# Self-attention in a decoder kernel: one score bank per head, three banks for the maxima, and projections a unit deeper

## The chip, the cores and the metric

The kernel runs on one core of a Trainium2 chip. The metric is the device time of one execution in microseconds (us). The engines are TensorE (PE in the rows, PEld for its weight loads), VectorE (DVE), ScalarE (ACT), GpSimd (POOL) and SyncE (SP, which here only issues DMAs). They run side by side, each in its own program order, and wait for one another through semaphores.

## The reference, cut to what matters

The reference is a decoder of four layers (width 256, batch 2, 1024 positions). The change touches two of its twelve blocks, the self-attentions of layer 0 and layer 3, both with 16 heads of 16:

```python
q, k, v = x @ Wq + bq, x @ Wk + bk, x @ Wv + bv      # layer 0: rotated q and k, no biases
dots = einsum('bhqd,bhkd->bhqk', q, k) * 16 ** -0.5
# layer 0 is causal: of the keys behind a query its sum of weights counts them all,
# but only keys up to the query weigh values
p = softmax(dots, axis=-1)
h = einsum('bhqk,bhkd->bhqd', p, v)
```

The comment on layer 0 is how the kernel treats it: row sums run over all keys, and the mask is applied after the softmax. In layer 3 `h` is half of a gated pair; its other half is another stage.

## The kernel before

`self_attention` is called twice, as `l0a` (`causal_after`, with rotation) and as `l3x_s` (with biases). It has two stretches.

*Projections.* 16 units of 512 positions each project queries or keys of 128 features (`project`, L446). To keep fp32 accuracy in bf16 products, each result is split in three bf16 parts. With rotation, VectorE multiplies by the tables (`split`, L649, L650), GpSimd adds (L415), ScalarE copies the first part (L599), GpSimd subtracts it (L419), ScalarE copies the second part (L606) and VectorE makes the third (`third`, L662). Without rotation ScalarE makes the first part from the bank, VectorE subtracts (L656) and GpSimd makes the third (L422). SyncE saves the parts to memory (`save`, L351) and loads them back as stacks, rows of part products of four heads (`load_stacks`, L366). Parts stand in a ring of `RING = 4`; a unit's first part waits until the save four units back has landed. Between the units stand the value projections (`values`) and, from unit 8 on, five maxima each.

*Slot loop.* A group of four heads (`it`) has two phases, one for each half of the queries, and a phase has `KT = 8` slots, one for each 128 keys: 128 slots in all. A slot has four score matmuls (L497, or L495 where only row sums are wanted, `sums_alone`), the exponential on ScalarE (L634, L630), a mask on GpSimd where the diagonal is met (L434), and, one slot later, the weighing of the values (`weigh`, L530): four heads side by side, each with 32 columns of weights for 16 features and a sum. The maxima for a later phase run in the same slots, four a slot: a matmul into one of two banks (`maximum`, L469) and a reduction on VectorE (L678). They are `LEAD` ahead of the slots. After the 32 maxima of a phase VectorE takes the least and splits it in three parts (`rows`, L685 to L694), TensorE turns them (L479), ScalarE copies (L612) and SyncE places the rows in the stacks (L373), which the scores of the next phase need. At the end of a phase ScalarE copies the output (`take`, L618), TensorE turns it (`turn`, L540) and VectorE divides (`finish`).

The eight banks: four for scores (two heads each, read by one exponential), one for the weighed values, one for turns, two for maxima. Every engine's order is the written order of its block; there is no scheduler.

## Time and profile before

| | us |
|---|---|
| median of three runs (7030.89 to 7102.53) | 7093.48 |
| the profiled execution, its own time | 7065.07 |
| its span, first to last instruction | 7063.2 |
| mean granted TensorE clock | 0.89 |

The span is one execution. A busy time counts every instruction of an engine in a stretch, overlaps included. A timeline row merges instructions that follow closely: `x8` is eight of them, and the second number is from the start of the first to the end of the last. The bracket at its end is how long the engine had been idle before, and who ended that.

### The profile page before, as it was taken

What the parts mean: (1) busy time and instruction counts of PE and PEld (TensorE: products, weight loads), DVE (VectorE), ACT (ScalarE), POOL (GpSimd) and SP (SyncE); (2) the same over time, 40 slices, a digit from 0 to 9 for tenths busy, and PEclk for the clock granted to TensorE, in tenths of its full rate; (3) what the DMA queues carried; (4) which work ended last, traced back from release to release, by engine and by line L of the source; (5) the groups of instructions that cost most, each with busy time, mean ns of one, the idle gap of its engine ahead of it and who ended that gap; (6) DMA issues with size and microseconds to landing.
All of it is one profiled execution on the core that took longest, in us unless ns stands there. A gap on an engine that the chain in (4) does not pass through costs nothing. (4 is left out here: it accounts for less than half of the span.)

```text
span 7063.2 us, 74083 instructions
## 1 busy us (share of the span) xinstructions
PE 5567.9 (79%) x25918; PEld 3422.4 (48%) x25918; DVE 3744.9 (53%) x6466; ACT 2040.3 (29%) x2894; POOL 758.4 (11%) x542
## 2 busy tenths in 40 slices
PE   5787776998772577598777787788776898797999
PEld 2233222665451333385566666666642225454665
DVE  3675685113347669555455555555635875313443
ACT  1465784121621210122222222222213563111000
POOL 2221000001001234102110111111110000001000
PEclk7899898998985899669889998999888998898999
DMA  3120000000000000000000000000003210101110
GB/s 74 31 33 13 5 1 12 18 18 20 6 8 21 12 17 0 9 3 30 0 11 5 5 5 5 5 1 5 4 23 63 32 22 6 39 0 37 54 40 25
DMA packets 89086, 126.54 MB, mean 18 GB/s; under 512 B 11976, under 2 KB 62288, under 8 KB 88536
## 3 DMA queue, kind: packets, MB, share of 16 engines
q1 hardware_dynamic: 88792, 122.62, 7.5%
q8 instruction: 184, 3.01, 0.2%
q14 instruction: 110, 0.90, 0.0%
HBM read 107.52 MB, written 14.68 MB: 17 GB/s over the span
## 5 line engine op out<-in xcount | busy, mean ns | idle before, releaser
L678 DVE TENSOR_REDUCE l0a_negmax<-l0a_ps 128x1 f32<-128x512 f32 x512 | 329.7, 687 | 83.6 <-PE l0a_ps L469 81.6
L678 DVE TENSOR_REDUCE l3x_s_negmax<-l3x_s_ps 128x1 f32<-128x512 f32 x512 | 331.2, 687 | 78.5 <-PE l3x_s_ps L469 78.0
L1080 PE MATMUL l0x_rho<-l0x_z,l0x_sel 128*77 128x512 f32 x616 | 302.2, 614 | 76.2 <-DVE l0x_z L1044 69.3
L1015 ACT ACTIVATE l0x_h<-l0x_feT,l0x_txb 128x1024 f32 x308 | 329.6, 1139 | 22.9 <-DVE l0x_z L1044 22.4
L469 PE MATMUL l0a_ps<-l0a_stack 112*128 112x512 bf16 x512 | 206.8, 409 | 118.5 <-DVE l0a_negmax L678 99.6
L634 ACT ACTIVATE l3x_s_pt<-l3x_s_ps 128x1024 f32<-128x1024 f32 x256 | 248.5, 1021 | 126.7 <-PE l3x_s_ps L497 124.8
L2618 PE MATMUL l3a_p_ps<-l3a_wsb,xT 128*128 128x512 f32 x512 | 242.4, 637 | 49.2 <-issue 41.0
L469 PE MATMUL l3x_s_ps<-l3x_s_stack 112*128 112x512 bf16 x512 | 201.2, 397 | 86.5 <-DVE l3x_s_negmax L678 60.1
L1372 DVE SCALAR_TENSOR_TENSOR x_res<-l0f_e_ps,l0f_wgt,x_res 128x256 f32<-128x256 f32 x128 | 61.9, 484 | 388.9 <-PE l0f_e_ps L1332 388.9
L1320 PE MATMUL l0f_e_ps<-xT,l0f_e_w 128*128 128x512 f32 x512 | 226.4, 596 | 10.8 <-DMA l0f_e_b<-in_l0f_b 10.8
L1320 PE MATMUL l3f_s_ps<-xT,l3f_s_w 128*128 128x512 f32 x512 | 224.0, 599 | 12.6 <-DMA l3f_s_w<-in_l3f_sd 12.6
L1332 PE MATMUL l0f_e_ps<-l0f_e_w,l0f_e_hT 128*128 128x256 f32 x1024 | 225.6, 379 | 0.0
L1080 PEld LDWEIGHTS l0x_rho<-l0x_z,l0x_sel 128*77 128x77 f32 x616 | 79.5, 148 | 297.7 <-DVE l0x_z L1044 208.4
L2184 DVE TENSOR_TENSOR_SCAN l2a_r_M<-l2a_r_dl,l2a_r_kv 128x1024 f32<-128x1024 f32 x64 | 213.7, 3339 | 5.8
L634 ACT ACTIVATE l0a_pt<-l0a_ps 128x1024 f32<-128x1024 f32 x192 | 186.6, 1022 | 100.4 <-PE l0a_ps L497 98.4
L1332 PEld LDWEIGHTS l0f_e_ps<-l0f_e_w,l0f_e_hT 128*128 128x128 f32 x1024 | 194.6, 190 | 38.4 <-issue 13.4
L1044 DVE SCALAR_TENSOR_TENSOR l0x_z<-l0x_h,l0x_w_col,l0x_z 128x1024 f32<-128x1024 f32 x154 | 197.8, 1285 | 12.2 <-issue 0.9
L2829 POOL TENSOR_TENSOR l3a_i_Lm<-l3a_i_LT,l3a_masks 128x512 f32<-128x512 f32 x96 | 124.9, 1301 | 724.2 <-PE l3a_i_ps L2751 369.5
L2618 PEld LDWEIGHTS l3a_p_ps<-l3a_wsb,xT 128*128 128x128 f32 x512 | 104.4, 206 | 183.7 <-issue 181.7
L469 PEld LDWEIGHTS l3x_s_ps<-l3x_s_stack 112*128 112x128 bf16 x512 | 49.6, 97 | 288.9 <-DVE l3x_s_negmax L678 251.3
L1356 ACT ACTIVATE l0f_e_hT<-l0f_e_ps,l0f_e_b 128x512 f32<-128x512 f32 x128 | 88.0, 688 | 351.3 <-PE l0f_e_ps L1320 351.3
L469 PEld LDWEIGHTS l0a_ps<-l0a_stack 112*128 112x128 bf16 x512 | 50.1, 98 | 283.6 <-DVE l0a_negmax L678 245.6
(779 smaller groups left out, 12048.8 us busy)
## 6 DMA issues: line engine op xcount, KB each, us to landing
l0a_stack<-l0a_parts SPq DMA_DIRECT2D x112, 128.0 KB, 7.3
l3x_s_stack<-l3x_s_parts SPq DMA_DIRECT2D x112, 128.0 KB, 7.6
l0f_e_w<-in_l0f_W SPq DMA_DIRECT2D x16, 512.0 KB, 4.6
l3f_e_w<-in_l3f_g SPq DMA_DIRECT2D x8, 1024.0 KB, 5.0
l3f_e_w<-in_l3f_u SPq DMA_DIRECT2D x8, 1024.0 KB, 7.2
l3f_e_w<-in_l3f_d SPq DMA_DIRECT2D x8, 1024.0 KB, 9.9
l0a_parts<-l0a_part SPq DMA_DIRECT2D x16, 384.0 KB, 2.6
l3x_s_parts<-l3x_s_part SPq DMA_DIRECT2D x16, 384.0 KB, 2.6
```

The costliest lines, as they stand in the source:

```text
L469: pe.matmul(ps[:, TOP + i % 2, :], stack[it % 2][0][0:SR - 3, hd, q0:q0 + P], stack[it % 2][1][0:SR - 3, hd, kh * 512:(kh + 1) * 512], sta ...
L634: act.activation(pt[:, n % 4], ps[:, 2 * pr:2 * pr + 2, :], ACT.Exp, scale=DH ** -0.5).then_inc(s["ex"], 1)
L678: dve.tensor_reduce(negmax[:, p % 2, t, hd, kh:kh + 1], ps[:, TOP + i % 2, :], AX.X, ALU.max, negate=True).then_inc(s["mx"], 1)
L1015: last = act.activation(h[:, t % 2, k, :], feT[:, k, bass.ds(bi * S, S)], ACT.Tanh, bias=txb[:, k, bass.ds(bi * S2 + t, 1)])
L1044: dve.scalar_tensor_tensor(out=z[:, t % 2, :], in0=h[:, t % 2, 0, :], scalar=w_col[:, 0:1], in1=z0[:, t % 2, :], op0=ALU.mult, op1=ALU.add ...
L1080: last = pe.matmul(rho[0:S2, hf, :], sel[:, S2 - 1 - t:2 * S2 - 1 - t], z[:, t % 2, hf * 512:(hf + 1) * 512], start=(t == 0), stop=(t == S ...
L1320: last = pe.matmul(ps[:, 2 * (m % 2) + g, :], w1_sb[:, j, g, k, m * P:(m + 1) * P], srcT[:, k, n * 512:(n + 1) * 512], start=(k == 0), sto ...
L1332: last = pe.matmul(ps[:, 4 + t, 0:D], hT[:, u % 2, m, t * P:(t + 1) * P], w2_sb[:, j, m, :], start=(m == 0), stop=(m == MI - 1))
L1356: act.activation(hT[:, u % 2, m, :], ps[:, 2 * (m % 2), :], ACT.Relu, bias=b_sb[:, j, m:m + 1]).then_inc(s["h"], 1)
L2184: dve.tensor_tensor_scan(M[:, u % 2, :], dl[:, k:k + 1].broadcast_to([P, S]), kv[:, u % 2, :], 0.0, ALU.mult, ALU.add).then_inc(s["M"], 1)
L2618: last = pe.matmul(ps[:, t % 4, :], c.xT[:, k, t * P:(t + 1) * P], w_sb[:, k, :], start=(k == 0), stop=(k == KC - 1))
L2829: pool.tensor_tensor(Lm[:, g], LT[:, g], mask((M_J16, M_J32, M_J64)[(n - 6) // 2]), ALU.mult).then_inc(s["lm"], 1)
```

## The change

- The scores have three banks of their own, one head each, and are read by one exponential a head; the maxima have three banks; one is for the weighed values and one for turns. In a slot scores and maxima alternate, and the weighing comes last.
- The least of the maxima stays on VectorE (`least`); its splitting moves to GpSimd (`rows`), after the mask of the third slot of a phase. TensorE's turn of the rows comes a slot earlier, and the maxima run 20 ahead of a phase instead of 12 (`LEAD`).
- v holds 17 columns a head instead of 32. GpSimd no longer clears v, and TensorE and VectorE no longer wait for GpSimd's constants before the first unit.
- The ring of parts has 8 slots, `f` 3. In a unit GpSimd subtracts for the unit before ahead of its sum, VectorE takes the third part two units back. All value projections stand after unit 3.
- A stack is loaded in three pieces: the first half of the queries (a phase earlier, once the scores that used it are done), the keys, the second half of the queries.
- One mask for four heads instead of two for two.

```diff
-    LEAD = MXP + 12
-    RING = 4
+    LEAD = MXP + 20
+    RING = 8
+    FR = 3
...
-        PV, MISC, TOP = 4, 5, 6
+        PV, MISC, TOP = 3, 4, 5
...
-                load_stacks(0)
-                load_stacks(1)
-                for u in range(4, U):
+                load_first_queries(0)
+                load_keys(0)
+                for u in range(4, 8):
+                    save(u)
+                load_first_queries(1)
+                load_keys(1)
+                for u in range(8, U):
                     save(u)
                 place_rows(0)
...
+                for it in range(ITS):
+                    if 2 <= it + 1 < ITS:
+                        load_keys(it + 1)
+                    place_rows(2 * it + 1)
+                    if it + 2 < ITS:
+                        load_first_queries(it + 2)
                     if it + 1 < ITS:
-                        load_stacks(it + 1)
-                    place_rows(2 * it + 1)
+                        place_rows(2 * it + 2)
...
+                pool.memset(v[:, :, :, DH:VW], 1.0)
+                pool.memset(ones_v[:], 0.0)
...
                 for par in range(2):
                     pool.memset(stack[par][1][96:128], 1.0)
                     pool.drain()
-                pool.tensor_copy(ident16[:], c.ident[:])
-                pool.memset(nm_pad[:], 0.0)
-                pool.memset(v[:], 0.0)
-                pool.memset(ones_v[:], 0.0)
-                pool.drain()
-                pool.memset(v[:, :, :, DH:DH + 1], 1.0)
-                pool.memset(ones_v[:, DH:DH + 1], 1.0)
-                pool.drain()
                 pool.sem_inc(s["init"], 1)
...
+                def rows(p):
+                    pool.wait_ge(s["least"], p + 1)
+                    if p >= 2:
+                        pool.wait_ge(s["nm_mm"], p - 1)
+                    least = nm[:, p % 2]
+                    for a in range(3):
+                        row = nm_pad[:, p % 2, :, :, a:a + 1]
+                        last = pool.tensor_copy(row, least)
+                        if a < 2:
+                            pool.drain()
+                            pool.tensor_tensor(least, least, row, ALU.subtract)
+                            pool.drain()
+                    last.then_inc(s["nm"], 1)
...
                         if u >= 1:
...
+                            pool.tensor_tensor(f[:, w % FR], f[:, w % FR], part[:, w % RING, 0], ALU.subtract).then_inc(s["rest"], 1)
+                        if u < U:
...
+                            pool.tensor_tensor(f[:, u % FR], t12[:, u % 2, 0], t12[:, u % 2, 1], ALU.add).then_inc(s["summed"], 1)
...
+                    if u == U - 2:
+                        rows(0)
...
+                        pool.wait_ge(s["ex"], HC * (g + 1))
+                        mk = c.lower[:].rearrange("p (a n) -> p a n", a=1).broadcast_to([P, HC, P])
+                        pool.tensor_tensor(masked[:, g % 2], pt[:, g % 2, :, j * P:(j + 1) * P], mk, ALU.mult).then_inc(s["dg"], 1)
+                    if g % KT == ROWS_AT - 2 and g // KT + 1 < PH:
+                        rows(g // KT + 1)
...
+                    if i % (2 * MXP) == MXP:
+                        pe.wait_ge(stacked_q1[it % 2], 16 * NPROD * (it // 2 + 1))
+                    if i >= 3:
+                        pe.wait_ge(s["mx"], i - 2)
                     q0 = qh * HALF + t * P
-                    pe.matmul(ps[:, TOP + i % 2, :], stack[it % 2][0][0:SR - 3, hd, q0:q0 + P],
+                    pe.matmul(ps[:, TOP + i % 3, :], stack[it % 2][0][0:SR - 3, hd, q0:q0 + P],
...
-                def scores(g, pr):
...
-                    if g >= 1:
-                        pe.wait_ge(s["ex"], 2 * (g - 1) + pr + 1)
-                    if kt == 0 and pr == 0:
+                    if n >= 3:
+                        pe.wait_ge(s["ex"], n - 2)
...
+                    if sums_alone(g):
+                        t = kt - KT // 2
+                        lhs, rhs = sq[0:SR, hd, t * P:(t + 1) * P], sk[0:SR, hd, HALF:S]
+                    else:
+                        lhs, rhs = sk[0:SR, hd, kt * P:(kt + 1) * P], sq[0:SR, hd, qh * HALF:(qh + 1) * HALF]
+                    pe.matmul(ps[:, n % 3, :], lhs, rhs, start=True, stop=True).then_inc(s["sc"], 1)
...
-                pe.wait_ge(s["init"], 1)
+                top = 0
                 for u in range(4):
                     project(u)
-                for w in range(4):
+                for w in range(NT // 2):
...
+                pe.wait_ge(s["init"], 1)
+                pe.wait_ge(s["v_ready"], NT // 2)
...
                     project(u)
-                    if u < 12:
-                        values(u - 4)
-                    for _ in range(5):
-                        if top < LEAD:
+                    while top < LEAD * (u - 7) // (U - 8):
+                        maximum(top)
+                        top += 1
+                rows(0)
+                pe.wait_ge(s[free_of_unit], U)
+                for g in range(SLOTS + 1):
+                    for hd in range(HC):
+                        if g < SLOTS:
+                            scores(g, hd)
+                        if top < MX:
                             maximum(top)
                             top += 1
...
                     if g >= 1:
                         weigh(g - 1)
-                    more(3)
-                    if g % KT == KT - 3 and g // KT + 1 < PH:
+                    if g % KT == ROWS_AT and g // KT + 1 < PH:
                         rows(g // KT + 1)
...
+                first(0)
+                for u in range(U):
+                    if rope:
+                        second(u)
+                    if u + 1 < U:
+                        first(u + 1)
+                    if not rope:
+                        second(u)
```

TensorE, a plain slot of l0a's loop (second half of the queries). Before, from the scores on (L497 scores, L469 maxima, L530 weighing):

```order
L497 MATMUL l0a_ps<-l0a_stack 128x512 [waits l0a_ex]
L497 MATMUL l0a_ps<-l0a_stack 128x512
L469 MATMUL l0a_ps<-l0a_stack 128x512 [waits l0a_mx]
L497 MATMUL l0a_ps<-l0a_stack 128x512 [waits l0a_ex]
L497 MATMUL l0a_ps<-l0a_stack 128x512
L469 MATMUL l0a_ps<-l0a_stack 128x512 [waits l0a_mx] x2
L530 MATMUL l0a_ps<-l0a_pt,l0a_v 32x512 [waits l0a_ex]
L530 MATMUL l0a_ps<-l0a_pt,l0a_v 32x512 x3
L469 MATMUL l0a_ps<-l0a_stack 128x512 [waits l0a_mx]
```

And now (L536 scores, L509 maxima, L566 weighing):

```order
L536 MATMUL l0a_ps<-l0a_stack 128x512 [waits l0a_ex]
L509 MATMUL l0a_ps<-l0a_stack 128x512 [waits l0a_mx]
L536 MATMUL l0a_ps<-l0a_stack 128x512 [waits l0a_ex]
L509 MATMUL l0a_ps<-l0a_stack 128x512 [waits l0a_mx]
L536 MATMUL l0a_ps<-l0a_stack 128x512 [waits l0a_ex]
L509 MATMUL l0a_ps<-l0a_stack 128x512 [waits l0a_mx]
L536 MATMUL l0a_ps<-l0a_stack 128x512 [waits l0a_ex]
L509 MATMUL l0a_ps<-l0a_stack 128x512 [waits l0a_mx]
L566 MATMUL l0a_ps<-l0a_pt,l0a_v 17x512 [waits l0a_ex]
L566 MATMUL l0a_ps<-l0a_pt,l0a_v 17x512 x3
```

The weighing moved behind all four maxima, it has 17 columns instead of 32, and each score matmul waits for an exponential of its own.

GpSimd, the first units of l0a's projections. Before (L415 is the sum, L419 the subtraction):

```order
L415 TENSOR_TENSOR l0a_f<-l0a_t 128x512 [waits l0a_rot] x2
L419 TENSOR_TENSOR l0a_f<-l0a_f,l0a_part 128x512 [waits l0a_p0]
L415 TENSOR_TENSOR l0a_f<-l0a_t 128x512 [waits l0a_p2,l0a_rot]
L419 TENSOR_TENSOR l0a_f<-l0a_f,l0a_part 128x512 [waits l0a_p0]
L415 TENSOR_TENSOR l0a_f<-l0a_t 128x512 [waits l0a_p2,l0a_rot]
```

And now (L457 the sum, L452 the subtraction):

```order
L457 TENSOR_TENSOR l0a_f<-l0a_t 128x512 [waits l0a_rot]
L452 TENSOR_TENSOR l0a_f<-l0a_f,l0a_part 128x512 [waits l0a_p0]
L457 TENSOR_TENSOR l0a_f<-l0a_t 128x512 [waits l0a_rot]
L452 TENSOR_TENSOR l0a_f<-l0a_f,l0a_part 128x512 [waits l0a_p0]
L457 TENSOR_TENSOR l0a_f<-l0a_t 128x512 [waits l0a_rot]
L452 TENSOR_TENSOR l0a_f<-l0a_f,l0a_part 128x512 [waits l0a_p0]
```

The subtraction for a unit moved ahead of the sum for the next.

SyncE, the first saves and loads of l0a. Before (L351 saves, L366 loads):

```order
L351 DMA l0a_parts<-l0a_part 128x3x512 [waits l0a_p2] x4
L366 DMA l0a_stack<-l0a_parts 16x4x1024 [waits l0a_saved3,l0a_saved2,l0a_init,l0a_saved1,l0a_saved0]
L366 DMA l0a_stack<-l0a_parts 16x4x1024 x13
L366 DMA l0a_stack<-l0a_parts 16x4x1024 [waits l0a_saved3,l0a_saved2,l0a_init,l0a_saved1,l0a_saved0]
L366 DMA l0a_stack<-l0a_parts 16x4x1024 x13
L351 DMA l0a_parts<-l0a_part 128x3x512 [waits l0a_p2] x12
```

And now (L355 saves, L363 loads):

```order
L355 DMA l0a_parts<-l0a_part 128x3x512 [waits l0a_p2] x4
L363 DMA l0a_stack<-l0a_parts 16x4x512 [waits l0a_saved2,l0a_saved3,l0a_saved1,l0a_saved0]
L363 DMA l0a_stack<-l0a_parts 16x4x512 x6
L363 DMA l0a_stack<-l0a_parts 16x4x1024 [waits l0a_init]
L363 DMA l0a_stack<-l0a_parts 16x4x1024 x6
L363 DMA l0a_stack<-l0a_parts 16x4x512 x7
L355 DMA l0a_parts<-l0a_part 128x3x512 [waits l0a_p2] x4
L363 DMA l0a_stack<-l0a_parts 16x4x512 [waits l0a_saved2,l0a_saved3,l0a_saved1,l0a_saved0]
L363 DMA l0a_stack<-l0a_parts 16x4x512 x6
```

Saves 4 to 7 moved ahead of the loads for the second group, and the loads came in pieces, the first without waiting for the constants.

## Rows read from the trace of the kernel before

**Rows 1.** Busy time by stretches: engine busy us, granted clock, DMA share, GB/s.

```profile
26.30:222.30 196.00, 107.41 (x241) 48.56 (x242) 65.26 (x106) 21.91 (x34) 53.56 (x40) 0.74 0.25 51
222.30:669.80 447.50, 385.85 (x2764) 139.85 (x2764) 332.39 (x596) 280.25 (x478) 93.38 (x128) 0.96 0.20 26
5268.30:5399.20 130.90, 66.59 (x177) 31.38 (x178) 45.64 (x74) 21.27 (x34) 34.00 (x24) 0.73 0.39 76
5399.20:5835.90 436.70, 393.94 (x2128) 117.01 (x2128) 326.91 (x588) 265.57 (x287) 0.00 (x0) 0.98 0.21 26
```

**Rows 2.** Timeline, both starts: start, us, engine, line, operation, [idle before <-releaser].

```profile
26.25 7.13 POOL L398 MEMSET l0a_stack<- 32x4096 bf16 x2 [24.31 <-POOLq L52]
...
42.37 15.77 PE L446 MATMUL l0a_ps<-xT,l0a_in_w 128*128 128x512 f32 x32 [18.05 <-POOLq L407]
...
5284.36 9.34 PE L446 MATMUL l3x_s_ps<-xT,l3x_in_w 128*128 128x512 f32 x16 [18.02 <-POOLq L407]
```

**Rows 3.** Timeline, the waits for a save, l0a and l3x_s.

```profile
117.10 0.63 ACT L599 ACTIVATE l0a_part<-l0a_f 128x512 bf16<-128x512 f32 x1 [20.23 <-DMA l0a_parts<-l0a_part]
...
5341.28 0.69 ACT L601 ACTIVATE l3x_s_part<-l3x_s_ps,l3x_in_bqk 128x512 bf16<-128x512 f32 x1 [31.83 <-DMA l3x_s_parts<-l3x_s_part]
...
5342.00 0.75 DVE L656 SCALAR_TENSOR_TENSOR l3x_s_f<-l3x_s_ps,l3x_in_bqk,l3x_s_part 128x512 f32<-128x512 f32 x1 [32.29 <-ACT l3x_s_part L601]
```

**Rows 4.** Timeline, a late unit of l0a and the next.

```profile
174.87 5.70 PE L446 MATMUL l0a_ps<-xT,l0a_in_w 128*128 128x512 f32 x8
...
188.18 5.87 PE L446 MATMUL l0a_ps<-xT,l0a_in_w 128*128 128x512 f32 x8
```

**Rows 5.** Timeline, plain slots of l3x_s.

```profile
5566.91 0.60 PE L497 MATMUL l3x_s_ps<-l3x_s_stack 115*128 115x512 bf16 x2
5567.11 2.59 DVE L678 TENSOR_REDUCE l3x_s_negmax<-l3x_s_ps 128x1 f32<-128x512 f32 x4 [0.55 <-PE l3x_s_ps L469]
...
5568.00 0.90 PE L469 MATMUL l3x_s_ps<-l3x_s_stack 112*128 112x512 bf16 x2
...
5568.83 1.07 PE L530 MATMUL l3x_s_ps<-l3x_s_pt,l3x_s_v 128*32 128x512 f32 x8
...
5569.83 0.39 PE L469 MATMUL l3x_s_ps<-l3x_s_stack 112*128 112x512 bf16 x1
```

**Rows 6.** Timeline, four warm units of l0a and a GpSimd sum.

```profile
73.73 13.90 PE L446 MATMUL l0a_ps<-xT,l0a_in_w 128*128 128x512 f32 x32
...
93.84 1.26 POOL L415 TENSOR_TENSOR l0a_f<-l0a_t 128x512 f32<-128x512 f32 x1 [2.66 <-DVE l0a_t L650]
```

**Rows 7.** DMA view of 451 to 466 us: the load of one stack.

```profile
DMA packets 1023, 1.71 MB, mean 114 GB/s; under 512 B 195, under 2 KB 195, under 8 KB 1021
```

**Rows 8.** Timeline, maxima between the projections of l3x_s.

```profile
5370.57 3.07 DVE L678 TENSOR_REDUCE l3x_s_negmax<-l3x_s_ps 128x1 f32<-128x512 f32 x5
5371.30 0.10 PEld L469 LDWEIGHTS l3x_s_ps<-l3x_s_stack 112*128 112x128 bf16 x1 [2.22 <-DVE l3x_s_negmax L678]
```

**Rows 9.** Timeline, end of the projections of l0a.

```profile
216.88 0.60 ACT L612 ACTIVATE l0a_nm_row<-l0a_ps 128x512 bf16<-128x512 f32 x1 [3.01 <-PE l0a_ps L479]
...
222.28 1.01 PE L497 MATMUL l0a_ps<-l0a_stack 115*128 115x512 bf16 x2 [2.67 <-DMA l0a_stack<-l0a_nm_row]
```

**Rows 10.** Instructions that write l0a_ps: duration min/median/max ns.

```profile
L630 ACT ACTIVATE l0a_pt<-l0a_ps x128: 589/597/649, 238.6 to 648.1; 128x512 f32<-128x512 f32 x128
```

**Rows 11.** Timeline, masks, a phase end and a diagonal weighing of l0a.

```profile
439.43 0.73 POOL L434 TENSOR_TENSOR l0a_masked<-l0a_pt,lower 128x256 f32<-128x256 f32 x1
...
443.98 0.10 PEld L469 LDWEIGHTS l0a_ps<-l0a_stack 112*128 112x128 bf16 x1 [3.01 <-DVE l0a_negmax L678]
...
452.58 0.85 PE L530 MATMUL l0a_ps<-l0a_pt,l0a_ones_v 128*32 128x384 f32 x8
...
453.25 0.40 PE L530 MATMUL l0a_ps<-l0a_masked,l0a_v 128*16 128x128 f32 x8
...
453.80 0.39 PE L469 MATMUL l0a_ps<-l0a_stack 112*128 112x512 bf16 x1
```

More of the change, by code:

```diff
@@ L262 @@
 SLOT = 32
+VW = DH + 1
 NC4 = H // HC
@@ L326, in self_attention @@
         stacked = [st.sem(f"stacked{par}") for par in range(2)]
+        stacked_q1 = [st.sem(f"stacked_q1{par}") for par in range(2)]
         rowed = [st.sem(f"rowed{par}") for par in range(2)]
@@ L340, in self_attention @@
         for g in range(SLOTS):
-            masks_before.append(masks_before[-1] + (2 if diagonal(g) is not None else 0))
+            masks_before.append(masks_before[-1] + (1 if diagonal(g) is not None else 0))
             weighed.append(weighed[-1] + (0 if sums_alone(g) else 1))
@@ L591, in _, with first, second @@
             def _(act):
-                for u in range(U + 1):
-                    if u < U:
-                        b, m, which, h = units[u]
-                        act.wait_ge(s["summed"] if rope else s["proj"], u + 1)
-                        if u >= RING:
-                            act.wait_ge(saved[u % RING], 16 * (u // RING))
-                        if rope:
-                            act.activation(part[:, u % RING, 0], f[:, u % 2], ACT.Copy).then_inc(s["p0"], 1)
-                        else:
-                            act.activation(part[:, u % RING, 0], ps[:, u % 4, :], ACT.Identity,
-                                           bias=weights["bqk"][:, which, m:m + 1]).then_inc(s["p0"], 1)
-                    if u >= 1:
-                        w = u - 1
-                        act.wait_ge(s["rest"], w + 1)
-                        act.activation(part[:, w % RING, 1], f[:, w % 2], ACT.Copy).then_inc(s["p1"], 1)
+                def first(u):
+                    b, m, which, h = units[u]
+                    act.wait_ge(s["summed"] if rope else s["proj"], u + 1)
+                    if u >= RING:
+                        act.wait_ge(saved[u % RING], 16 * (u // RING))
+                    if rope:
+                        act.activation(part[:, u % RING, 0], f[:, u % FR], ACT.Copy).then_inc(s["p0"], 1)
+                    else:
+                        act.activation(part[:, u % RING, 0], ps[:, u % 4, :], ACT.Identity,
+                                       bias=weights["bqk"][:, which, m:m + 1]).then_inc(s["p0"], 1)
+                def second(u):
+                    act.wait_ge(s["rest"], u + 1)
+                    act.activation(part[:, u % RING, 1], f[:, u % FR], ACT.Copy).then_inc(s["p1"], 1)
+                first(0)
+                for u in range(U):
+                    if rope:
+                        second(u)
[3 more added lines that the diff above has]
+                        second(u)
                 def copy_rows(p):
@@ L653, in split @@
                         dve.wait_ge(s["p0"], u + 1)
-                        if u >= 2:
-                            dve.wait_ge(s["p2"], u - 1)
-                        dve.scalar_tensor_tensor(out=f[:, u % 2], in0=ps[:, u % 4, :], scalar=weights["bqk"][:, which, m:m + 1],
+                        if u >= FR:
+                            dve.wait_ge(s["p2"], u - FR + 1)
+                        dve.scalar_tensor_tensor(out=f[:, u % FR], in0=ps[:, u % 4, :], scalar=weights["bqk"][:, which, m:m + 1],
                                                  in1=part[:, u % RING, 0], op0=ALU.add, op1=ALU.subtract).then_inc(s["rest"], 1)
@@ L741, in _ @@
                             top += 1
+                    if top == MX and g % KT == ROWS_AT - 2:
+                        least(PH - 1)
+                        top += 1
                     if g % KT == 1 and g >= KT:
```

205 lines of the change are left out of this document (82 added, 123 removed).

## The prediction

> **What bounds the kernel now.** I read the busy time by stretches first, then the timelines of the stretches that the diff touches. The two self-attentions, l0a (causal, with rotation) and l3x_s, take 1211 of the 7065 us. Each is a projection stretch and a slot loop [rows 1]: 196.0 and 447.5 us, 130.9 and 436.7 us. The reader is to see the clock column: 0.74 and 0.73 in the projections, where every engine is idle most of the time, and 0.96 and 0.98 in the loops. So the projections are bound by chains of waits, the loops by something near an engine's rate.
>
> Projections: TensorE first waits 18 us for GpSimd's constants in both stages [rows 2]. ScalarE later waits 20.23 and 31.83 us for a save of parts to land, since the ring has four slots and save 4 stands behind 28 loads on the queue [rows 3]. In l0a a late unit (one projection, five maxima) takes 188.18 - 174.87 = 13.31 us [rows 4]: projection, rotation, sum, split and maxima run one after another, because VectorE takes the third part of unit u-1 only after GpSimd has done the sum of unit u.
>
> Loop: a plain slot takes 2.59 + 0.55 = 3.14 us by VectorE's row [rows 5]. VectorE is idle 0.55 us in it. TensorE waits for a free bank: with two banks the fourth maximum can only come after the weighing, which holds TensorE 1.00 us (5568.83 to 5569.83). Nobody is full, and TensorE is nearest.
>
> **The change, part by part.**
>
> *Start.* TensorE no longer waits for the constants: it begins when GpSimd begins, near 26.3 instead of 42.37, and near 5268.3 instead of 5284.36. What GpSimd still has to clear takes between 7.13 us (the stacks alone) and the 16.1 of now [rows 2]; I take 9, since of v only one column in 17 is still cleared. The first sum then starts near 35.5, behind the projections of units 0 to 3: hidden.
>
> *Units 0 to 7 of l0a.* Four units from a cold clock take 15.8 us [rows 2], four warm ones 13.9 us, so 0.43 us a record [rows 6]. The eight value projections now stand together: 64 records of half the width, 64 x 0.215 = 13.8, with about 1 us of waits 15. GpSimd's chain in the new order (a sum of 1.26 [rows 6], ScalarE's copy of 0.63 [rows 3], a subtraction of the same width) gives at most 3.2 us a unit, under TensorE's 3.5. Stage time 15.8 + 15 + 13.9 = 45; the first load of stacks (1.4 MB, at 1.71 MB in some 13 us [rows 7]) is issued after save 3, near 27, and lands by about 40: hidden. If it were late, the first maximum would wait.
>
> *Units 8 to 15 of l0a.* Each now has 6.5 maxima. VectorE's third part is of a unit finished long before. From projection to projection: 3.5 for the eight records, 0.15 to VectorE, three VectorE operations at 0.6, then reductions every 0.6 (five in 3.07 us [rows 8]). TensorE may issue the last maximum 0.73 us after the start of the reduction three before it (5370.57 to 5371.30 [rows 8]), so 2.5 x 0.6 + 0.73 + 0.22 after the first. Sum 7.9 us. The uncertain term is the clock: the eight records took 5.70 us in the late unit [rows 4] against 3.5 warm [rows 6], so part of them ran at the 1.2 GHz level after TensorE had waited. With 5.70 it is 10.1. I take 8.6, nearer to the warm row, as TensorE's gaps shrink from 5 us to 2. The page "TensorE: Matmul & The Clock Gate" of the Trainium skill (The HAM clock gate) says that the throttled state is the default and that activity releases it; if the remaining gaps counted as idleness, every unit would cost the 10.1, 12 us more in all. Eight units: 69 us.
>
> *End of the projections.* After the last maximum issue: three reductions 1.8, two third parts 1.2, two save issues 1, then the row placement, 5.4 us from the copy to the first score [rows 9], less the 1.3 that the copy and its hand-over take early: 8 us. Sum 45 + 69 + 8 = 122 against 196.0: **74 us**, with bounds 63 (all cold) and 80. The ring's 20.23 us is inside this.
>
> *l3x_s.* 9.3 cold [rows 2], values 14.8, four units 6.9: 31 us. A late unit: four records 1.74, hand-over 0.2, ScalarE 0.69 and VectorE 0.75 [rows 3], then 2.45 as above: 5.8, or 6.95 at the mixed clock; I take 6.2, so 50. End 6. Sum 87 against 130.9: **44 us** (38 to 47), the 31.83 inside it.
>
> *Loop slots.* Scores and maxima alternate over three banks each. TensorE: eight matmuls 0.22 apart (two in 0.60, one alone 0.38 [rows 5]), 0.1 more at the change to the narrow weighing (the second maximum of the pair at 5568.00 begins 0.90 - 0.39 later, at 5568.51, and the weighing 0.32 after it instead of 0.22), 1.00 for it: 2.84. VectorE: 4 x 0.6 = 2.4. ScalarE: four exponentials of 512 at 0.597 [rows 10], 2.39 even unpipelined. Bank check: the fourth maximum needs the first one's reduction, begun 0.43 after that maximum, plus 0.73 = 1.16 us, against 1.3 us of distance: just free. So a plain slot goes from 3.14 to 2.84. A diagonal one weighs for 1.22 us (452.58 to 453.80 [rows 11]): 3.06. GpSimd's one mask over four heads (1.26 us, as its 512-wide sum [rows 6]) ends some 0.7 us before its weighing. Slots with sums alone have no weighing and stay at VectorE's 4 x 0.6 and a little, 2.45.
>
> *Phase ends.* The splitting in three parts sat on VectorE between two reductions and made TensorE wait 3.01 us for a bank, up to the weight load at 443.98 [rows 11]. On GpSimd it has a slot and a half of cover, 4 us. Its 16-wide operations are not in the trace; the five cost between nothing and 0.73 each (its 256-wide mask [rows 11]), 3.6 us: covered at either end. What stays per phase: two groups of four small matmuls 0.9, the wait for the output copy 0.4, VectorE's finish 0.4: 1.7 us. Before it was (436.7 - 117 x 3.14 - 11 x 2.6) / 16 = 2.5, with 2.6 assumed for the eleven slots that have no maxima left.
>
> *Sums of the loops.* l3x_s: 115 x 2.84 + 13 x 2.39 (no maxima left) + 16 x 1.7 = 385 against 436.7: **52 us**. l0a: 64 x 3.06 + 32 x 2.84 + 32 x 2.45 = 365, less 8 for the last slots, plus 27, and 2% for the clock of 0.96: 391 against 447.5: **56 us**. If the phase ends stay as dear as now, 38 and 28; if they vanish, 60 and 70.
>
> *Loads.* First queries are fetched a phase earlier. The keys still start when the old scores are done, but the maxima now run 20 ahead instead of 12, so they are wanted after three slots, not five: about 1 us left of the slot and 3 x 2.84 + 0.9, 10.4 us. In the load now, 1.71 MB had moved 14 us after the first issue [rows 7]; the keys are its first half, 8.3 us. Hidden, with 2 us to spare.
>
> **Sum.** 74 + 44 + 52 + 56 = 226 us. Against the profiled 7065 that is 6839; against the median of 7093, 6867. I say **6860**.
>
> **Rivals.**
> 1. *The loops keep their pace* (chance 0.13): the three-bank margin is only 0.14 us, and each exponential, mask or finish that comes late pushes VectorE's next reduction and with it the fourth maximum past the weighing, as now. For it: a phase now loses 2.5 us to such pushes. Against: VectorE would have to be late in most slots, and it has 0.4 us of idle time in each to catch up. Then 118 us remain: 6965.
> 2. *The keys land late* (0.05): if all 14 us were needed, 3.6 us x 6 groups x 2 stages = 43 us go: 6905.
> 3. *Slower, by the width of the weights* (0.03): v is packed to 17 columns instead of 32. If TensorE then runs the four heads one after another, a weighing costs 8 x 0.43 = 3.4 us, 2.4 more in 224 slots, +540 - 226: about 7400. It decides above 2.0 us a weighing (1.0 + 226/224). Against it: the masked weighing with 16 columns runs beside its neighbours now: eight records inside 0.40 us at 453.25 [rows 11]. The page "TensorEngine Tiling (Array Packing)" (Tiling Modes) gives column tiles of 32 that work independently; by that 17 columns cost what 32 do, and the rows agree for 16.
>
> **How the numbers follow.** Forecast 0.79, rivals 0.13, 0.05, 0.03. The likeliest case by its bounds gains 167 to 257: from 7031 (fastest run) - 257 = 6774 to 7093 - 167 = 6926. The range 6780 to 6950 adds rival 2 and the upper part of the clock's bounds, and leaves out most of rivals 1 and 3. A measurement here can tell about 1%, 71 us. Faster by more: all of the forecast, rival 2 and most of rival 1, 0.94; within 1% only if the loops also lose some 50 us, 0.03; slower 0.03.
>
> **What will show it.** First TensorE instruction of l0a near 26 us, scores from about 148 us (now 222) and in l3x_s from about 5355 less the gain before it; no ScalarE wait for a save; a plain slot of 2.84 us with VectorE idle 0.4; no TensorE wait of over 2 us for the maxima at a phase end; weighing still 1.0 us. Wrong would be: a slot at 3.1, TensorE waiting for stack loads in the loop, or late units above 10 us.

## The result and the profile after

| | us |
|---|---|
| after, median of four runs (6828.26 to 6843.79) | 6841.26 |
| before, median of four runs beside it | 7067.65 |
| ratio, 95% interval | 0.9677 [0.9615, 0.9738] |
| the profiled execution after, its own time (span 6841.5) | 6843.22 |

Forecast: 6860, range 6780 to 6950; about 226 us come off, as the sum had said. In a later session, seven runs of the same kernel against eleven of before gave 0.9756 [0.9731, 0.9782]: 6870.37 against 7032.71, 162 us (the ratio is not that of these two medians). Why the two sessions differ is taken up in the last experiment.

The same four stretches after the change, busy time by stretches (they answer to [rows 1]):

```profile
26.90:150.20 123.30, 94.53 (x248) 43.95 (x249) 68.44 (x109) 21.92 (x34) 52.24 (x44) 0.90 0.32 82
150.20:534.40 384.20, 368.31 (x2760) 130.71 (x2760) 295.77 (x515) 287.74 (x671) 98.94 (x139) 0.98 0.17 30
5088.40:5183.50 95.10, 66.26 (x185) 31.77 (x186) 48.73 (x77) 21.28 (x34) 28.19 (x28) 0.84 0.43 105
5183.50:5563.60 380.10, 369.49 (x2120) 113.11 (x2120) 297.12 (x507) 279.95 (x543) 18.43 (x75) 0.99 0.17 30
```

The projections fell from 196.0 to 123.3 and from 130.9 to 95.1 us, the loops from 447.5 to 384.2 and from 436.7 to 380.1: 228.4 us. The clock column of the projections rose from 0.74 and 0.73 to 0.90 and 0.84.

Timeline of l0a's projections (L484 projects, L509 is a maximum; a `q` behind an engine's name, here and below, is its sequencer, which issues and waits):

```profile
26.93 13.97 PE L484 MATMUL l0a_ps<-xT,l0a_in_w 128*128 128x512 f32 x32 [1.98 <-PEq L52]
...
75.01 0.81 PE L509 MATMUL l0a_ps<-l0a_stack 112*128 112x512 bf16 x3
...
97.94 5.29 PE L484 MATMUL l0a_ps<-xT,l0a_in_w 128*128 128x512 f32 x8
...
103.07 0.81 PE L509 MATMUL l0a_ps<-l0a_stack 112*128 112x512 bf16 x3
...
107.84 3.60 PE L484 MATMUL l0a_ps<-xT,l0a_in_w 128*128 128x512 f32 x8
...
111.27 0.81 PE L509 MATMUL l0a_ps<-l0a_stack 112*128 112x512 bf16 x3
```

TensorE starts with GpSimd. Late units begin their maxima at 103.07 and 111.27, and over all eight they lie 7.6 to 10.0 us apart [rows 4: 13.31]; the eight records took 5.29 us in one and 3.60 in the next. Busy time by stretches over these two sets of records (the granted clock stands third from the end):

```profile
97.94:103.07 5.13, 5.13 (x9) 2.02 (x8) 1.51 (x3) 0.63 (x1) 0.94 (x1) 0.67 0.52 123
107.84:111.27 3.43, 3.43 (x9) 1.43 (x8) 1.51 (x3) 0.63 (x1) 0.34 (x1) 1.00 0.00 0
```

Timeline of l3x_s, ScalarE's first part of unit 4 (L620) and second part of unit 3 (L625), SyncE's loads (L363) and the first maxima:

```profile
5112.85 0.69 ACT L620 ACTIVATE l3x_s_part<-l3x_s_ps,l3x_in_bqk 128x512 bf16<-128x512 f32 x1 [14.32 <-PE l3x_s_ps L484]
...
5113.43 0.62 ACT L625 ACTIVATE l3x_s_part<-l3x_s_f 128x512 bf16<-128x512 f32 x1
...
5117.96 9.71 SPq L363 DMA_DIRECT2D l3x_s_stack<-l3x_s_parts  x21
...
5129.71 3.20 PE L509 MATMUL l3x_s_ps<-l3x_s_stack 112*128 112x512 bf16 x6 [10.04 <-DMA l3x_s_stack<-l3x_s_parts]
```

TensorE stood 10.04 us for the first stack. This wait was not in the forecast, though the trace of the kernel before has one like it (L469 is a maximum there), which neither the rows above nor the prediction name:

```profile
5325.60 1.03 PE L469 MATMUL l3x_s_ps<-l3x_s_stack 112*128 112x512 bf16 x2 [14.68 <-DMA l3x_s_stack<-l3x_s_parts]
```

Timeline of l3x_s's loop (L566 weighing, L704 reductions, L440 GpSimd's first copy of the splitting, L519 the turn):

```profile
5302.06 1.05 PE L566 MATMUL l3x_s_ps<-l3x_s_pt,l3x_s_v 128*17 128x512 f32 x8
...
5303.69 2.48 DVE L704 TENSOR_REDUCE l3x_s_negmax<-l3x_s_ps 128x1 f32<-128x512 f32 x4 [0.35 <-PE l3x_s_ps L509]
...
5304.90 1.05 PE L566 MATMUL l3x_s_ps<-l3x_s_pt,l3x_s_v 128*17 128x512 f32 x8
...
5313.97 0.26 POOL L440 CAST l3x_s_nm_pad<-l3x_s_nm 128x16 bf16<-128x16 f32 x1 [22.04 <-DVE l3x_s_nm L713]
...
5318.15 0.40 PE L519 MATMUL l3x_s_ps<-l3x_s_ident,l3x_s_nm_pad 128*128 128x128 bf16 x4
```

From weighing to weighing 5304.90 - 5302.06 = 2.84 us; VectorE is idle 0.35, and GpSimd begins the splitting 4.2 us before TensorE turns the rows.

### The profile page after: what moved, and what is told of

It reads as the page before. It is cut to its first block and busy times, and to the rows that moved or that the text cites. A ratio compares the mean times of both kernels' runs of the same rounds, so it can differ in the third digit from the quotient of the medians.

```text
span 6841.5 us, 74365 instructions
## 1 busy us (share of the span) xinstructions
PE 5531.7 (81%) x25918; PEld 3420.0 (50%) x25918; DVE 3683.1 (54%) x6306; ACT 2061.7 (30%) x3342; POOL 776.9 (11%) x636
## 3 DMA queue, kind: packets, MB, share of 16 engines
HBM read 107.52 MB, written 14.68 MB: 18 GB/s over the span
## 5 line engine op out<-in xcount | busy, mean ns | idle before, releaser
L704 DVE TENSOR_REDUCE l3x_s_negmax<-l3x_s_ps 128x1 f32<-128x512 f32 x512 | 318.9, 683 | 49.5 <-PE l3x_s_ps L509 49.5
L704 DVE TENSOR_REDUCE l0a_negmax<-l0a_ps 128x1 f32<-128x512 f32 x512 | 316.2, 683 | 42.2 <-PE l0a_ps L509 42.2
L660 ACT ACTIVATE l3x_s_pt<-l3x_s_ps 128x512 f32<-128x512 f32 x512 | 268.5, 603 | 100.2 <-PE l3x_s_ps L536 100.1
L660 ACT ACTIVATE l0a_pt<-l0a_ps 128x512 f32<-128x512 f32 x384 | 202.2, 624 | 82.2 <-PE l0a_ps L536 82.2
L509 PE MATMUL l3x_s_ps<-l3x_s_stack 112*128 112x512 bf16 x512 | 196.0, 388 | 24.3 <-DVE l3x_s_negmax L704 14.3
L509 PE MATMUL l0a_ps<-l0a_stack 112*128 112x512 bf16 x512 | 194.2, 384 | 20.8 <-DVE l0a_negmax L704 20.7
L536 PE MATMUL l0a_ps<-l0a_stack 115*128 115x512 bf16 x512 | 196.3, 391 | 14.4 <-DMA l0a_stack<-l0a_nm_row 6.7
L536 PE MATMUL l3x_s_ps<-l3x_s_stack 115*128 115x512 bf16 x512 | 192.5, 384 | 8.7 <-DMA l3x_s_stack<-l3x_s_nm_row 4.7
```

What stands on the lines that cost most here:

```text
L509: pe.matmul(ps[:, TOP + i % 3, :], stack[it % 2][0][0:SR - 3, hd, q0:q0 + P], stack[it % 2][1][0:SR - 3, hd, kh * 512:(kh + 1) * 512], sta ...
L536: pe.matmul(ps[:, n % 3, :], lhs, rhs, start=True, stop=True).then_inc(s["sc"], 1)
L660: act.activation(pt[:, g % 2, hd], ps[:, n % 3, :], ACT.Exp, scale=DH ** -0.5).then_inc(s["ex"], 1)
L704: dve.tensor_reduce(negmax[:, p % 2, t, hd, kh:kh + 1], ps[:, TOP + i % 3, :], AX.X, ALU.max, negate=True).then_inc(s["mx"], 1)
```

## The experiments

Stretches in us: projections and loop of l0a, projections and loop of l3x_s. The projections run from TensorE's first instruction to the first score, the loop from there to TensorE's last. Each row is one profiled execution.

| kernel | l0a | l0a loop | l3x_s | l3x_s loop |
|---|---|---|---|---|
| changed | 123.3 | 383.4 | 95.0 | 379.3 |
| two banks | 130.2 | 423.7 | 103.2 | 429.7 |
| weighing earlier | 123.6 | 383.4 | 95.0 | 380.0 |
| splitting on VectorE | 125.6 | 393.7 | 101.5 | 390.7 |
| old order in late units | 154.9 | 383.3 | 97.9 | 379.2 |
| ring of 4 | 123.4 | 383.1 | 101.7 | 379.5 |
| start waits | 122.0 | 385.7 | 100.4 | 378.8 |
| save 3 early | 123.1 | 384.4 | 87.9 | 379.2 |
| 32 columns | 126.9 | 384.5 | 98.4 | 380.9 |
| projections between maxima | 100.0 | 383.6 | 72.5 | 378.7 |
| changed, again | 123.5 | 383.6 | 98.2 | 379.4 |

How far one execution differs from the next can be read in the rows that leave a stretch as it was. In l3x_s the projections of the changed kernel, of its second profile, of the kernel with the weighing earlier and of that with the old order in l0a lie between 95.0 and 98.2 us; in l0a the projections that no variant touches agree within 0.5 us, and the loops within 2.6 (l0a) and 0.8 (l3x_s). A difference of 3 us in l3x_s's projections says nothing by itself.

**Two banks for the maxima.**

```diff
-                    if i >= 3:
-                        pe.wait_ge(s["mx"], i - 2)
+                    if i >= 2:
+                        pe.wait_ge(s["mx"], i - 1)
...
-                    pe.matmul(ps[:, TOP + i % 3, :], stack[it % 2][0][0:SR - 3, hd, q0:q0 + P],
+                    pe.matmul(ps[:, TOP + i % 2, :], stack[it % 2][0][0:SR - 3, hd, q0:q0 + P],
...
-                    dve.tensor_reduce(negmax[:, p % 2, t, hd, kh:kh + 1], ps[:, TOP + i % 3, :], AX.X, ALU.max,
+                    dve.tensor_reduce(negmax[:, p % 2, t, hd, kh:kh + 1], ps[:, TOP + i % 2, :], AX.X, ALU.max,
```

> The changed kernel with two banks for the maxima instead of three, everything else as changed. Theory (the third bank is what shortens a slot): the fourth maximum of a slot must then wait for the reduction of the second, begun 1.25 us into the slot, plus 0.73, so it is issued at 1.98 instead of 1.54 and the weighing 0.44 later; a plain slot goes from 2.84 to about 3.3 us, the loop of l3x_s from 380 to about 430, that of l0a from 384 to about 425 (96 of its slots have a weighing). Late units of the projections get some 0.6 us longer each, 5 us a stage. Rival (the order of a slot and the score banks of one head do it, two banks would be enough): a plain slot within 0.05 of 2.84 and the loops within 5 us.

A slot of its timeline:

```profile
5439.51 1.05 PE L566 MATMUL l3x_s_ps<-l3x_s_pt,l3x_s_v 128*17 128x512 f32 x8
...
5441.14 2.48 DVE L704 TENSOR_REDUCE l3x_s_negmax<-l3x_s_ps 128x1 f32<-128x512 f32 x4 [0.81 <-PE l3x_s_ps L509]
5441.16 0.38 PE L509 MATMUL l3x_s_ps<-l3x_s_stack 112*128 112x512 bf16 x1
...
5441.89 0.39 PE L509 MATMUL l3x_s_ps<-l3x_s_stack 112*128 112x512 bf16 x1
...
5442.81 1.05 PE L566 MATMUL l3x_s_ps<-l3x_s_pt,l3x_s_v 128*17 128x512 f32 x8
```

From weighing to weighing 3.30 us: the third maximum, at 5441.89, comes 0.73 us after the second (5441.16), not 0.44, and waits for the reduction that began at 5441.14 (0.75 later). So the waiting begins one maximum earlier than in the theory, at the same price for the slot. Both loops grew by what the third bank was to be worth, 40 and 50 us.

**Weighing ahead of the last maximum.**

```diff
-                        if top < MX:
+                        if top < MX and hd < HC - 1:
                             maximum(top)
...
                         weigh(g - 1)
+                    if top < MX:
+                        maximum(top)
+                        top += 1
```

> The changed kernel with the weighing put back ahead of the last maximum of a slot, as it was before; banks and all else as changed. Theory (banks decide, the place of the weighing does not): with three banks the last maximum is issued right behind the weighing and its reduction still ends in time; a plain slot stays within 0.05 us of 2.84 and both loops within 5 us of 380 and 384. Rival (it matters that the weighing stands last): the last maximum comes 1.0 us later to VectorE, a slot goes to 3.0 or 3.1 and a loop grows by 20 us or more.

Nothing moved: with three banks the weighing's place does not matter.

**Splitting on VectorE.**

```diff
+                    for a in range(3):
+                        row = nm_pad[:, p % 2, :, :, a:a + 1]
+                        last = dve.tensor_copy(row, least_of)
...
-                    if u == U - 2:
-                        rows(0)
...
-                    if g % KT == ROWS_AT - 2 and g // KT + 1 < PH:
-                        rows(g // KT + 1)
```

> The changed kernel with the splitting of the least maxima back on VectorE, right behind the least, five small operations and their drains; the place where TensorE turns the rows stays. Theory (VectorE is the one that a phase end makes late): five operations at some 0.2 to 0.3 us put the following reductions 1.3 to 1.8 us back, a slot has 0.36 us to catch up, so each of 15 phase ends costs TensorE about 1.3 us: both loops grow by some 20 us, to about 400 and 404. Rival (three banks and VectorE's spare time absorb it): both loops within 4 us of 380 and 384.

The loops grew by 10 and 11 us, between the two: the five operations took some 1.2 us on VectorE and cost TensorE 10.3 / 15 = 0.7 us a phase end. That VectorE's spare time absorbs the rest is the likely reading, not a measured one.

**The old order in the late units.**

```diff
-                    third(u - 2)
+                    third(u - 1)
...
+                        for part_of in ((1, 0) if u > 8 else (0, 1)):
```

> The changed kernel with the old order of GpSimd and VectorE in the late units of l0a alone: GpSimd's sum for a unit ahead of its subtraction for the unit before, VectorE's third part one unit back, from unit 9 on. Theory (the chain of rotation, sum, split and maxima was what made a late unit 13.3 us): VectorE's third part must again wait for sum 1.64, copy 0.63, subtraction 1.16, copy 0.63 and hand-overs, some 4.5 us more a unit before the reductions begin; late units go from 9.0 to about 13.5 us, l0a's projection stretch from 123 to about 155. Rival (the third bank and the values that are gone from the late units made them shorter): a late unit stays under 10 us and the stretch under 130. The rest of the kernel does not change in either.

Its timeline (L510 is a maximum here, L626 ScalarE's second part, L689 VectorE's third):

```profile
112.08 0.81 PE L510 MATMUL l0a_ps<-l0a_stack 112*128 112x512 bf16 x3
...
116.05 0.63 ACT L626 ACTIVATE l0a_part<-l0a_f 128x512 bf16<-128x512 f32 x1 [12.06 <-POOL l0a_f L453]
...
116.71 0.69 DVE L689 TENSOR_TENSOR l0a_part<-l0a_f,l0a_part 128x512 bf16<-128x512 f32 x1 [3.15 <-ACT l0a_part L626]
...
118.06 2.40 PE L510 MATMUL l0a_ps<-l0a_stack 112*128 112x512 bf16 x4 [5.17 <-DVE l0a_negmax L705]
...
125.81 0.81 PE L510 MATMUL l0a_ps<-l0a_stack 112*128 112x512 bf16 x3
```

A late unit now takes 125.81 - 112.08 = 13.73 us. VectorE stands 3.15 us for ScalarE's second part and TensorE 5.17 for a bank: the chain of before is back, and with it 32 us of l0a's projections.

**A ring of four.**

```diff
-    RING = 8
+    RING = 4
```

> The changed kernel with a ring of four slots for the parts instead of eight; the order of saves and loads and all else as changed. Theory (the waits of 20 and 32 us went because saves 4 to 7 now stand ahead of the second group's loads and the value projections ahead of unit 4, not because of the eight slots): no part waits more than 1 us for a save in l0a; the projection stretches stay within 2 us of 123 (l0a) and within 4 us of 95 (l3x_s, where saves 4 to 7 stand behind 21 loads and units 7 and 8 come close). Rival (the depth of the ring took the waits away): ScalarE again waits 10 us or more for a save and each stretch grows by as much.

l0a kept its time to 0.1 us. In l3x_s ScalarE waited once:

```profile
5136.78 0.69 ACT L620 ACTIVATE l3x_s_part<-l3x_s_ps,l3x_in_bqk 128x512 bf16<-128x512 f32 x1 [13.94 <-DMA l3x_s_parts<-l3x_s_part]
```

and the stretch grew by 6.7 us over the changed kernel's first profile, by 3.5 over its second. So the deeper ring is not what took away the 20 us that ScalarE waited in l0a [rows 3]; which of the other changes did it (saves 4 to 7 ahead of the second loads, the values ahead of unit 4, loads in pieces) is not separated here. Of the 32 us in l3x_s more than half went without the ring, and 14 needed it; neither theory had l3x_s right.

**TensorE waits for the constants.**

```diff
+                pe.wait_ge(s["init"], 1)
                 for u in range(4):
```

> The changed kernel with one wait put back: TensorE's first projection of either stage waits for GpSimd's constants. Theory (the start was worth what GpSimd still needs): the projections begin some 9.1 us after GpSimd's first instruction instead of beside it; l0a gets back about 2.5 us of that, which TensorE now loses between the value projections, so l0a's stretch from the start of GpSimd grows by 5 to 7 us, to about 129, and that of l3x_s by about 9, to 104. Rival (hidden, since GpSimd can't take the first sum before it is through with the constants anyway): both stretches within 2 us of 123 and 95.

From GpSimd's first instruction (27.09 and 5137.16) to the first score it was 131.2 and 109.6 us, 7.9 and 14.5 more than changed (in l3x_s 11.3 more than its second profile), both above the theory. Of the 9.2 us that TensorE starts later, l0a hides 1.3; l3x_s hides nothing and lost 2 to 5 us more, its clock 0.79 instead of 0.84 and 0.81.

**Save 3 earlier in l3x_s.**

```diff
+                    if not rope and u == 3:
+                        second(u)
                     if u + 1 < U:
                         first(u + 1)
-                    if not rope:
+                    if not rope and u != 3:
                         second(u)
```

> The changed kernel with one step of ScalarE moved in l3x_s alone: the second part of unit 3 is taken ahead of the first part of unit 4, which stands behind the 14 us of value projections. Theory (TensorE's wait of 10.0 us for the first stack at 5129.71 in the changed kernel comes from there: the load can't be issued before save 3, and save 3 stands behind unit 4): the save is issued some 13 us earlier, the wait for the stack goes, and the projection stretch of l3x_s falls from 95 to about 85, or a little lower if TensorE's clock no longer falls in the wait. Rival (the load itself, 21 DMAs behind GpSimd's constants, is what is late): the stretch stays at 92 or more. l0a does not change.

```profile
5140.24 0.63 ACT L625 ACTIVATE l3x_s_part<-l3x_s_f 128x512 bf16<-128x512 f32 x1 [1.24 <-DVE l3x_s_f L684]
...
5145.52 10.74 SPq L363 DMA_DIRECT2D l3x_s_stack<-l3x_s_parts  x21
...
5159.99 0.81 PE L509 MATMUL l3x_s_ps<-l3x_s_stack 112*128 112x512 bf16 x3
```

ScalarE takes the second part of unit 3 at 5140.24, the loads go out from 5145.52, and nothing waits before the first maximum: the cause is shown. The stretch is 7.1 us shorter than in the changed kernel's first profile and 10.3 shorter than in its second, which is the whole wait. The 3 us between lie in the eight late units; busy time by stretches from the first maximum to the turn of the rows, in changed, changed again and here:

```profile
5129.71:5178.15 48.44, 34.41 (x80) 11.85 (x81) 35.19 (x58) 9.07 (x15) 9.40 (x13) 0.85 0.52 130
5165.13:5216.52 51.39, 37.60 (x80) 12.72 (x81) 35.19 (x58) 9.09 (x15) 9.40 (x13) 0.80 0.52 123
5159.99:5211.57 51.58, 35.95 (x81) 12.62 (x80) 35.84 (x59) 10.27 (x17) 11.47 (x15) 0.83 0.48 116
```

They vary by as much in the changed kernel itself, with the granted clock.

**Weights of 32 columns.**

```diff
-VW = DH + 1
+VW = 32
```

> The changed kernel with 32 columns of weights a head instead of 17 (the 15 more hold ones, their results are not read). Theory (the four heads lie side by side either way): the weighing of a slot stays at 1.05 us and both loops within 2 us of 384 and 380; GpSimd writes sixteen columns instead of one, some 3 to 8 us more at the start, of which the projection stretches see 0 to 5 us. Rival (the width of the weights sets the time of a weighing): a weighing differs by 0.1 us or more and the loops by 10 us or more.

A weighing matmul in l3x_s took 593 ns as with 17 (median of 1024 in either kernel), and the loops grew by 1 and 2 us, the first no more than executions differ. The projections lost 3.6 and 3.4: clearing took GpSimd 3.51 us instead of 0.55, and in l3x_s the value projections, where TensorE now waited 2.72 us for VectorE, took 17.0 us instead of 14.0.

**Projections between the maxima**, with save 3 early as above:

```diff
...
                 for u in range(8, U):
-                    project(u)
-                    while top < LEAD * (u - 7) // (U - 8):
-                        maximum(top)
-                        top += 1
+                    upto = LEAD * (u - 7) // (U - 8)
+                    one(upto)
+                    if u + 1 < U:
+                        project(u + 1, lambda: one(upto))
+                    while tops[0] < upto:
+                        one(upto)
...
```

Here `one` issues the next maximum, and `project` calls it behind each of its matmuls.

> The changed kernel with the step of ScalarE in l3x_s moved as in the experiment on save 3, and in both stages the projection of unit u+1 issued between the maxima of unit u, one maximum behind each of its matmuls, instead of behind them all. Theory (a late unit is still a chain: projection, 0.15 us, VectorE's three operations, reductions; TensorE waits in it and its clock falls): with the projection taken out of the chain a late unit is bound by VectorE, 3 + 6.5 operations at 0.6 us in l0a and 0.75 + 6.5 x 0.6 in l3x_s, with hand-overs 5.9 and 4.9 us instead of 9.0 and 6.5; the projection stretches fall from 123 to about 98 and from 95 to about 75, the loops stay; against the changed kernel the time falls by 40 to 45 us. Rival (units are bound by the clock or by loads): the granted clock stays below 0.9, the late units stay above 7.5 and 6 us and the gain under 15 us.

Busy time by stretches, the projections, and VectorE's operations (L690 opens a unit) between TensorE's:

```profile
26.13:126.16 100.03, 85.88 (x249) 40.62 (x249) 67.84 (x109) 21.98 (x34) 52.16 (x44) 0.96 0.41 100
...
5097.25:5169.73 72.48, 61.23 (x185) 29.77 (x186) 48.00 (x77) 21.44 (x34) 28.20 (x28) 0.93 0.56 138
```

```profile
91.50 0.69 DVE L690 TENSOR_TENSOR l0a_t<-l0a_ps,l0a_in_cs 128x512 f32<-128x512 f32 x1
...
91.76 1.02 PE L484 MATMUL l0a_ps<-xT,l0a_in_w 128*128 128x512 f32 x2
...
97.47 0.70 DVE L690 TENSOR_TENSOR l0a_t<-l0a_ps,l0a_in_cs 128x512 f32<-128x512 f32 x1
...
99.27 3.69 DVE L719 TENSOR_REDUCE l0a_negmax<-l0a_ps 128x1 f32<-128x512 f32 x6
...
102.85 0.70 DVE L690 TENSOR_TENSOR l0a_t<-l0a_ps,l0a_in_cs 128x512 f32<-128x512 f32 x1
```

A late unit takes 97.47 - 91.50 = 5.97 us, and the next 5.38; VectorE has no gap in them, and the clock of the two stretches is 0.96 and 0.93. The stretches are 23 and 22 us shorter, 45 in all, as expected; some 10 of l3x_s's are those of save 3. The time: 6781.5 us, median of six, ratio to before 0.9637 [0.9607, 0.9666], against the changed kernel's 0.9756 on the same chip. That is 89 us between the medians, twice what was expected. 45 of them lie in these stretches; where the others lie is not shown, since the one profiled execution (6817.8 us) is one of the two longest of the six. The next experiment has stages that vary by as much.

**The changed kernel, and before, again.**

> The changed kernel as it is, timed again beside the one with deeper projections, and profiled again. What is asked: how much of the time differs between two executions outside the two self-attentions. Theory (the stretches of the change repeat, the rest does not): 123, 384, 95 and 380 us within 1 us, while the two stages of cross attention, l2x and l3x_c, come out at either some 155 to 165 or some 195 to 215 us by the granted clock, whatever the change. Rival (the change itself moved those 45 and 49 us): l2x again near 155 and l3x_c again near 214.

> The kernel before as it is, for a second profile. What is asked: whether the two stages of cross attention, which no line of the change touches, run at their shorter time more often before than after. Theory (what the stretches gain is in part given back there, since after the change one or both mostly run long): l2x near 155 and l3x_c near 165, sum some 320, at a time near 7030; a time near 7070 would have one of them long. Rival (equal odds): one or both long, as in most profiles of the changed kernel, sum 365 or 410, at whatever time. The four stretches of the self-attentions come out within 2 us of the first profile.

> The kernel before as it is, for a third profile, with the same question and the same numbers as for the second: a sum of l2x and l3x_c near 320 at a time near 7030 under the theory that the change made them long more often, 365 or 410 under equal odds.

The stretches repeated less closely than expected: l3x_s's projections came out 3.2 us longer (1 was allowed), and the loops of before, 452 and 433 us in its second profile, differ from the first by 3.3 and 3.7 (2 were allowed). The two stages of cross attention, l2x (first row of each pair) and l3x_c (second), in before, before again, changed, changed again:

```profile
2959.76:3159.08 199.32, 188.89 (x897) 167.76 (x897) 113.77 (x192) 52.10 (x64) 0.00 (x0) 0.64 0.00 1
5883.79:6048.18 164.39, 134.86 (x897) 114.83 (x897) 124.54 (x196) 53.81 (x66) 0.00 (x0) 0.86 0.01 2
```

```profile
2965.48:3113.57 148.09, 137.30 (x896) 117.04 (x897) 111.26 (x192) 52.10 (x64) 0.00 (x0) 0.90 0.00 1
5837.02:6009.62 172.60, 143.94 (x897) 123.78 (x897) 124.48 (x196) 53.79 (x66) 0.00 (x0) 0.81 0.01 2
```

```profile
2825.67:2980.32 154.65, 142.04 (x897) 123.49 (x897) 111.27 (x192) 52.10 (x64) 0.00 (x0) 0.85 0.00 1
5607.07:5820.75 213.68, 185.94 (x896) 165.15 (x897) 127.24 (x196) 53.81 (x66) 0.00 (x0) 0.64 0.00 1
```

```profile
2822.97:3018.09 195.12, 183.72 (x897) 163.49 (x897) 113.46 (x192) 52.15 (x64) 0.00 (x0) 0.66 0.00 1
5646.07:5818.21 172.14, 140.84 (x896) 122.02 (x897) 125.03 (x196) 53.86 (x66) 0.00 (x0) 0.83 0.01 2
```

With the same instructions l2x takes some 150 or 195 us and l3x_c from 164 to 215, as the clock column has it. The changed kernel's 155 and 214 became 195 and 172, so the change does not fix them, as the theory said; but 172, and the 186 of the third profile of before, lie in neither of its bands. The sum of the two stages in three profiles of before: 364, 321, 340. In two of the changed kernel and nine of its variants: 365 to 410. So 321 at 7025 us came as the theory for the second profile said, 340 at 7050 us lies between theory and rival, and three profiles do not settle the odds. Outside these two stages, the four stretches and the waits at their starts all fourteen profiles agree within 16 us.

## Why the prediction was right, point by point

- *Start.* As said: 26.93 and 5088.48. The first units took 13.97 and 8.80 us instead of 15.8 and 9.3 [rows 2]: 2 us of idle time lay before them, not 18.
- *Units 0 to 7 of l0a.* 45 us forecast, 44.8 measured to the end of unit 7 (57.84 + 32 x 0.433 = 71.7, less 26.93), and that is luck: two errors of 2 us cancel, the first units as above and the values, 17.1 instead of 15, where TensorE stood for VectorE's copies. The stack was there in time.
- *Late units of l0a.* 69 forecast, 71.3 measured: the term lies between its warm and cold ends, as taken. Of seven units two have their records in 3.60 us, at a granted clock of 1.00, five in 4.5 to 5.3, at 0.67 to 0.78. The trace agrees with the rule cited from the Trainium skill ("TensorE: Matmul & The Clock Gate", The HAM clock gate) in these five; had every gap counted, the 10.1 us a unit of that sentence would have shown. TensorE's longest wait ahead of the records is 1.9 us in these two and in four of the five alike, so why two kept the clock stays open. The end took 7.2 us against 8.
- *l3x_s.* This is the step that failed: 44 us forecast, 35.8 came. The sum 31 + 50 + 6 has no term for the load of the first stack; it was shown hidden by l0a's times alone, and put at nothing in l3x_s without a reason. Measured were 31.2, a wait of 10.0, 48.4 and 5.3. In l3x_s ScalarE takes the first part of unit u+1 ahead of the second of unit u, so save 3 stood behind 14 us of value projections. The prediction counted what SyncE waits for, not what stands ahead of it on ScalarE. The experiment on save 3 shows it, and the 14.68 us of the same wait in the trace of before could have warned of it. Late units held, 50 against 48.4 and, in the second profile, 51.4.
- *Loops.* Plain slots 2.84 as computed, a diagonal one 3.06 (302.76 to 305.82), sums alone 2.41 (20 reductions in 12.05 us) against 2.45. Phase ends cost (380.1 - 115 x 2.84 - 13 x 2.39) / 16 = 1.4 us, not 1.7, and the 2% for l0a's clock was not needed: 63 and 57 us instead of 56 and 52. Nothing in the loops waited for the load of a stack. Undone one at a time, the third bank is worth 40 and 50 us of this and the splitting 10 and 11; the two need not add up, and what else shortened l0a's loop no run isolates. One step of the prediction does not come out of its rows: with 16 phase ends at 2.5 or at nothing its bounds for the loops would be 39 and 43, or 79 and 83, not 38 and 28, or 60 and 70. The measured gains lie inside either.
- *Rivals.* The loops that keep their pace appear once the third bank is taken away. Keys that land late did not occur in the loops. The narrow weights cost nothing, and at 17 columns, too, four heads lie side by side: eight records in 1.05 us. The trace agrees with the page "TensorEngine Tiling (Array Packing)" of the Trainium skill (Tiling Modes) there.
- *The sum.* 228 came off the stretches, and 222 off the time between the first two profiled executions, whose cross attention is nearly alike (364 and 368 us). That the medians of the first session also say 226 is luck: its four runs of before hold the two longest of all. Over all runs (20 of before, median 7040; 11 after, median 6864) 176 us arrived, and the only stages that the profiles show to vary enough for what is missing are l2x and l3x_c. Why these are longer more often after the change is open: no line of theirs changed, and with the projections between the maxima four of six times (6774 to 6783) were some 40 us below the profiled one, whose sum is 398. That the change causes it is not shown.

## What to carry to other kernels

A bank more is worth the distance that it puts between a matmul and the reduction that frees its bank; write that distance down for two and for three banks and the slot time follows. A load starts only when the last small step that it depends on has run. Moving a block of one engine's work (the values on TensorE) can push another engine's small step (the second part of unit 3 on ScalarE), and with it a DMA, far back; so follow every term from the engine that feeds it, in each stage by its own order. And where a stage that was not touched swings by 45 us, compare stretches, not totals, and profile the unchanged kernel twice before a difference of a few us is given a cause.

## What the runs showed of the hardware

- TensorE's granted clock took different courses over the same instructions. Busy time by stretches of l2x, in before the first two rows, in before again the third:

```profile
2998.50:3005.30 6.80, 6.20 (x44) 5.26 (x44) 5.37 (x11) 3.25 (x4) 0.00 (x0) 1.00 0.00 0
3005.30:3022.40 17.10, 16.99 (x69) 15.44 (x70) 8.81 (x15) 3.25 (x4) 0.00 (x0) 0.50 0.00 1
2975.30:3091.40 116.10, 108.99 (x785) 92.26 (x785) 96.93 (x169) 45.49 (x56) 0.00 (x0) 1.00 0.00 1
```

  In before the two levels took turns, 6.8 us at the upper one, which ended with a wait of 0.70 us for ScalarE, and 17.1 us at the lower one, in which TensorE was busy all but 0.1 us. In before again the upper level held for 116 us, with waits of about 0.25 us. This is the 199 against 148 us of the stage; what sets the course is open.
- Taking a wait of 10 us out of l3x_s did not raise the clock of the eight units behind it: 0.85 and 0.80 in two executions with the wait, 0.83 without. Filling TensorE's gaps within the late units did: with the projections between the maxima l0a's clock was 1.00 from 26.13 to 117.40 us.
